# Row maximum of a softmax across partitions: one GpSimd instruction in place of eight small matmuls

## The edit

The maximum is now taken in two parts (the first 8 chunks, then the last 4), each as its scores are ready, and the two are joined. GpSimd's `partition_all_reduce` then takes the maximum across the 125 partitions and leaves it on all of them. The eight small matmuls, VectorE's second reduction and ScalarE's copy of the shift are gone. The weighted values are copied by ScalarE to SBUF (`take_w`), which frees the bank, and VectorE normalises from that copy. VectorE's and ScalarE's queues in a step are reordered.

```diff
+EARLY = 4
 # GpSimd
+            def spread_max(s):
+                pool.wait_ge(max_ready, s + 1)
+                nc.gpsimd.tensor_tensor(held[0:CH, :], row_mx[0:CH, 0:1], row_mx[0:CH, 0:1], ALU.subtract)
+                nc.gpsimd.partition_all_reduce(shift[0:CH, :], row_mx[0:CH, :], channels=CH,
+                                               reduce_op=bass.bass_isa.ReduceOp.max).then_inc(shift_ready, 1)
...
                     probs_lo(s)
                     sums_lo(s)
...
+                    if p < 3 or then != LAST:
+                        spread_max(s + 1)
 # ScalarE
-            def take_shift(s):
-                act.wait_ge(shift_full, s + 1)
-                nc.scalar.activation(shift[0:CH, :]..., banks[0:CH, 0:REP, SPARE:SPARE + TQ], copy)
+            def take_w(s):
+                act.wait_ge(w_full, s + 1)
+                act.wait_ge(w_done, s + 1)
+                nc.scalar.activation(w_sb[:, :], banks[:, W_BANK, 0:2 * R], copy).then_inc(w_taken, 1)
...
-                    take_shift(s)
-                    k_hi_use(s + 1, 0)
-                    exp_use(s, 0)
-                    k_hi_use(s + 1, 1)
-                    exp_use(s, 1)
-                    probs_hi(s, 0)
-                    k_hi_use(s + 1, 2)
-                    exp_use(s, 2)
-                    probs_hi(s, 1)
-                    probs_hi(s, 2)
+                    for j in range(KUSES):
+                        k_hi_use(s + 1, j)
+                        exp_use(s, j)
+                        probs_hi(s, j)
                     if p % 2 == 1:
                         sums_hi(s)
+                        if p == 1 or then != LAST:
+                            take_w(s)
...
+                    take_w(s)      # even steps, after the copies of the values
 # VectorE
             def max_use(s):
-                dve.wait_ge(s_full, s + 1)
-                nc.vector.tensor_reduce(mx[0:CH, :], score.rearrange("p j c r -> p r j c"), AX.XY,
+                for h, (j0, j1) in enumerate(((0, EARLY), (EARLY, SB))):
+                    dve.wait_ge(s_full, 2 * s + (h + 1))
+                    nc.vector.tensor_reduce(mx[0:CH, h * R:(h + 1) * R],
+                                            score[:, j0:j1, :, :].rearrange("p j c r -> p r j c"), AX.XY,
+                                            ALU.max).then_inc(max_half, 1)
+                dve.wait_ge(max_half, 2 * s + 2)
+                nc.vector.tensor_tensor(row_mx[0:CH, :], mx[0:CH, 0:R], mx[0:CH, R:2 * R],
                                         ALU.max).then_inc(max_ready, 1)
-            def neg_max(s): ...
...
-                    for j in range(KUSES):
-                        subtract(s, j)
-                        k_lo_use(s + 1, j)
+                    k_lo_use(s + 1, 0)
+                    subtract(s, 0)
+                    subtract(s, 1)
+                    subtract(s, 2)
+                    k_lo_use(s + 1, 1)
+                    k_lo_use(s + 1, 2)
                     row_sum(s)
...
                     max_use(s + 1)
-                    neg_max(s + 1)
                     out_use(s, b, p)
 # TensorE
-                    if c == TURN_AT and turn:
-                        turn_max(s + 1)
...
                         if q == 1:
-                            pe.wait_ge(w_done, s + 1)
-                        k_use(s + 1, (p + 1) % PAIRS, q, (lambda: spread_max(s)) if q == 0 else None)
+                            pe.wait_ge(w_taken, s + 1)
+                        k_use(s + 1, (p + 1) % PAIRS, q)
```

More of the change, by code:

```diff
@@ L43 @@
 R = REP * TQ
-RH = R // 2
+EARLY = 4
 BANKC = 2
@@ L47 @@
 SPARE = BANKC * R
-PIECE = 64
 VW = 2 * D
@@ L65 @@
 W_BANK, LAST_BANK = 7, 6
-TURN_AT = 9
 V_LATE = (6, 7)
@@ L147, in flamingo_kernel @@
         ident = sb("ident", [128, 128])
-        ones = sb("ones", [128, 128])
-        ident_r = sb("ident_r", [128, 128], F32R)
         ones_r = sb("ones_r", [128, 128], F32R)
-        mx = sb("mx", [128, R], F32R)
-        negmax = sb("negmax", [128, 2], F32R)
+        mx = sb("mx", [128, 2 * R])
+        row_mx = sb("row_mx", [128, R])
         shift = sb("shift", [128, R])
+        held = sb("held", [128, 1])
         rs = sb("rs", [128, R])
@@ L156, in flamingo_kernel @@
         rs_lo = sb("rs_lo", [128, R], F32R)
-        rinv = sb("rinv", [128, R])
+        w_sb = sb("w_sb", [128, 2 * R])
         stats = sb("stats", [128, NT, 6])
@@ L189, in flamingo_kernel @@
         pt_lo = pt[:, NCH * R:2 * NCH * R].rearrange("p (c r) -> p c r", c=NCH)
+        rinv = w_sb[:, R:2 * R]
         score = banks[0:CH, 0:SB, 0:SPARE].rearrange("p j (c r) -> p j c r", c=BANKC)
@@ L237, in flamingo_kernel @@
         ident_ready = sem("ident_ready")
-        ones_set = sem("ones_set")
         consts_ready = sem("consts_ready")
@@ L260, in flamingo_kernel @@
         s_full = sem("s_full")
+        max_half = sem("max_half")
         max_ready = sem("max_ready")
-        maxt_full = sem("maxt_full")
-        negmax_ready = sem("negmax_ready")
-        shift_full = sem("shift_full")
+        w_taken = sem("w_taken")
         shift_ready = sem("shift_ready")
@@ L422, in _ @@
                                     base=0, pattern=[[-1, 128]], channel_multiplier=1).then_inc(ident_ready, 1)
[L423 to L427, removed]
+            nc.gpsimd.memset(ones_r[:, :].bitcast(F32), 1.0).then_inc(consts_ready, 1)
             def lo_part(n, slot, width, hi, lo, rows=128):
@@ L484, in body @@
                     sums_lo(s)
-                    if p != 2:
-                        continue
-                    if then == NEXT_BATCH:
+                    if p == 2 and then == NEXT_BATCH:
                         for q in range(PARTS):
                             ctx_lo(b * PARTS + (L_LOOP[g] + q), PART_SLOT[q], q)
-                    elif then == NEXT_GROUP:
+                    elif p == 2 and then == NEXT_GROUP:
                         lo_part(L_SWITCH, SLOT[L_SWITCH], W4, wk_hi[:, :], wk_lo[:, :])
@@ L494, in body @@
                         lo_part(L_SWITCH + 1 + PARTS, SLOT[L_SWITCH + 1 + PARTS], W4, wv_hi[:, :], wv_lo[:, :])
+                    if p < 3 or then != LAST:
+                        spread_max(s + 1)
             split_q(0, 0, 0)
+            spread_max(0)
             each_step(pool, body)
@@ L583, in split_q @@
                 nc.scalar.activation(qsh3[:, h, :], qo3[:, h, bass.ts(b, TQ)], copy).then_inc(qs_hi_ready, 1)
-            def take_shift(s):
-                act.wait_ge(shift_full, s + 1)
-                nc.scalar.activation(shift[0:CH, :].rearrange("p (h t) -> p h t", h=REP),
-                                     banks[0:CH, 0:REP, SPARE:SPARE + TQ], copy).then_inc(shift_ready, 1)
+            def take_w(s):
+                act.wait_ge(w_full, s + 1)
+                act.wait_ge(w_done, s + 1)
+                nc.scalar.activation(w_sb[:, :], banks[:, W_BANK, 0:2 * R], copy).then_inc(w_taken, 1)
             def exp_use(s, j):
@@ L657, in body @@
                     v_hi_use(v, c, V_LATE)
-                    if c == 4:
-                        take_shift(s)
-                    elif c in (6, 7):
+                    if c in (6, 7):
                         exp_use(s, c - 6)
@@ L672, in _ @@
             split_q(0, 0, False)
+            nc.scalar.activation(w_sb[:, 0:2], qo[:, 0:2], copy).then_inc(w_taken, 1)
             for q in range(KUSES):
@@ L802, in max_use @@
             def max_use(s):
-                dve.wait_ge(s_full, s + 1)
-                nc.vector.tensor_reduce(mx[0:CH, :], score.rearrange("p j c r -> p r j c"), AX.XY,
-                                        ALU.max).then_inc(max_ready, 1)
[L808 to L814, removed]
+                for h, (j0, j1) in enumerate(((0, EARLY), (EARLY, SB))):
[5 more added lines that the diff above has]
+                nc.vector.tensor_tensor(row_mx[0:CH, :], mx[0:CH, 0:R], mx[0:CH, R:2 * R],
+                                        ALU.max).then_inc(max_ready, 1)
             def subtract(s, j):
@@ L821, in subtract @@
                 nc.vector.tensor_tensor(third(j), score[:, j * BANKC:(j + 1) * BANKC, :, :], for_chunks,
-                                        ALU.add).then_inc(sub_done, 1)
+                                        ALU.subtract).then_inc(sub_done, 1)
             def row_sum(s):
@@ L828, in row_sum, with out_use @@
                                         ALU.add).then_inc(rs_ready, 1)
-            def out_use(s, b, p, bank=W_BANK):
-                dve.wait_ge(w_full, s + 1)
-                nc.vector.reciprocal(rinv[:, :], banks[:, bank, R:2 * R]).then_inc(rinv_ready, 1)
+            def out_use(s, b, p, bank=None):
+                if bank is None:
+                    dve.wait_ge(w_taken, s + 2)
+                    src = w_sb[:, :]
+                else:
+                    dve.wait_ge(w_full, s + 1)
+                    src = banks[:, bank, 0:2 * R]
+                nc.vector.reciprocal(rinv, src[:, R:2 * R]).then_inc(rinv_ready, 1)
```

(29 more changed lines are left out.)

## What the kernel has to compute

```python
q = (layernorm(x) @ wq).reshape(8, 56, 32, 128) / sqrt(128)
k = (ctx @ wk).reshape(8, 1500, 8, 128)      # 8 key/value heads, 4 query heads each
v = (ctx @ wv).reshape(8, 1500, 8, 128)
probs = softmax(q @ k.T, axis=-1)            # per query row, over 1500 keys
out = (probs @ v).reshape(8, 56, 4096) @ wo
x = x + tanh(g_xattn) * out
x = x + tanh(g_ffn) * ffn(layernorm(x))
```

## The kernel as it stood

| what | value |
|---|---|
| median of 3 runs | 1947.72 us (1945.66 to 1948.49) |
| time of the profiled execution | 1952.05 us |
| its span | 1950.2 us |
| TensorE busy (matmuls) | 1903.3 us, 98% |
| VectorE busy | 1112.3 us, 57% |
| ScalarE busy | 853.3 us, 44% |
| GpSimd busy | 820.3 us, 42% |

### Profiler output for the unedited kernel

How to read it: one execution, slowest core, us unless ns; L and a number is a source line. 1 busy time by engine, 2 the same in 40 slices (tenths; PEclk the granted TensorE clock), 3 DMA queues, 4 the chain that set the end, 5 groups by cost and what they waited for, 6 DMA issues and landing times.

```text
span 1950.2 us, 32641 instructions
## 1 busy us (share of the span) xinstructions
PE 1903.3 (98%) x13204; PEld 1748.5 (90%) x13204; DVE 1112.3 (57%) x1205; ACT 853.3 (44%) x1373; POOL 820.3 (42%) x459
## 2 busy tenths in 40 slices
PE   7999999999999999999999999999999999998988
PEld 6889999999999999998999999999999999997755
DVE  2136666566565566565665665655665666664455
ACT  3434445353545344544444343544344544443332
POOL 3324435253635253635525263625263634434352
PEclk9999999999999999999999999999999999999988
DMA  4610101010101010103301010101010010103310
GB/s 151 223 43 21 44 0 63 0 63 0 63 0 63 0 63 0 43 11 122 146 1 64 0 63 0 63 0 63 0 63 0 22 41 21 44 1 122 117 32 19
DMA packets 21615, 90.45 MB, mean 46 GB/s; under 512 B 2938, under 2 KB 2938, under 8 KB 19012
## 3 DMA queue, kind: packets, MB, share of 16 engines
q1 hardware_dynamic: 21572, 89.83, 13.4%
HBM read 81.56 MB, written 8.26 MB: 46 GB/s over the span
## 4 chain that ended last, share of the span: by engine, by line
PE 58%; issue 21%; POOL 14%; ACT 3%; DVE 2%; DMA 2%; POOLq 0%; SPq 0%; ACTq 0%; DVEq 0%
PE banks L956 19%; PE banks L958 18%; PE banks L957 18%; POOL pt L463 10%; POOL cx_lo L432 2%; DMA stage<-wq 1%; ACT cx_hi L529 1%; POOL qs_lo L456 1%; PE banks L1069 1%; PE banks L1059 1%; ACT qs_hi L583 0%; DVE mx L805 0%; ACT p_sb L595 0%; ACT pt L600 0%; POOL wv_lo L432 0%
## 5 line engine op out<-in xcount | busy, mean ns | idle before, releaser
L463 POOL TENSOR_TENSOR pt<-p_sb,pt 125x896 fp32r<-125x896 f32 x192 | 414.4, 2173 | 769.2 <-ACT pt L600 769.2
L956 PE MATMUL banks<-wv_hi,cx_hi 128*125 128x256 f32 x1536 | 432.0, 281 | 4.7 <-DVE v_lo L799 4.7
L957 PE MATMUL banks<-wv_lo,cx_hi 128*125 128x256 f32 x1536 | 431.8, 281 | 0.0
L958 PE MATMUL banks<-wv_hi,cx_lo 128*125 128x256 f32 x1536 | 431.2, 281 | 0.0
L956 PE MATMUL banks<-cx_hi,wk_hi 128*128 128x500 f32 (+1 forms) x832 | 332.2, 399 | 0.0
L958 PE MATMUL banks<-cx_hi,wk_lo 128*128 128x500 f32 (+1 forms) x832 | 325.8, 392 | 0.0
L957 PE MATMUL banks<-cx_lo,wk_hi 128*128 128x500 f32 (+1 forms) x832 | 325.0, 391 | 0.0
L799 DVE TENSOR_TENSOR v_lo<-banks,v_hi 125x256 fp32r<-125x256 f32 x384 | 157.9, 423 | 280.3 <-ACT v_hi L575 280.2
L432 POOL TENSOR_TENSOR cx_lo<-stage,cx_hi 128x1000 fp32r<-128x1000 f32 (+2 forms) x105 | 266.2, 2580 | 75.0 <-ACT cx_hi L529 69.2
L956 PEld LDWEIGHTS banks<-wv_hi,cx_hi 128*125 128x125 f32 x1536 | 286.2, 186 | 6.7 <-DVE v_lo L799 5.5
L957 PEld LDWEIGHTS banks<-wv_lo,cx_hi 128*125 128x125 f32 x1536 | 285.8, 186 | 1.3
(11 more groups left out here) (135 smaller groups left out, 3471.3 us busy)
## 6 DMA issues: line engine op xcount, KB each, us to landing
stage<-ctx SPq DMA_DIRECT2D x96, 500.0 KB, 4.3
stage<-wq SPq DMA_DIRECT2D x8, 1024.0 KB
stage<-wo SPq DMA_DIRECT2D x8, 1024.0 KB
q_dram<-qo SPq DMA_DIRECT2D x4, 896.0 KB, 8.2
o_dram<-qo SPq DMA_DIRECT2D x4, 896.0 KB, 3.5
qo<-q_dram SPq DMA_DIRECT2D x4, 896.0 KB, 4.6
qo<-o_dram SPq DMA_DIRECT2D x4, 896.0 KB, 7.0
stage<-wk SPq DMA_DIRECT2D x2, 1024.0 KB
```

The lines of the kernel that those rows point to most:

```text
L463: nc.gpsimd.tensor_tensor(third_of(pt_lo, j), third(j), third_of(pt_hi, j).bitcast(F32), ALU.subtract).then_inc(p_lo_done, 1)
L956: nc.tensor.matmul(dst, ah, bh, start=first, stop=False)
L957: nc.tensor.matmul(dst, ah, bl, start=False, stop=False)
L958: return nc.tensor.matmul(dst, al, bh, start=False, stop=last)
```

## Measured

The kernel now needs 13.9% more time.

The changed kernel took 2216.36 us (median of 4 runs, 2214.56 to 2225.04) against 1948.11 us before: a ratio of 1.1385, 95% interval 1.1351 to 1.1419, so 268 us slower. The profiled execution has a span of 2212.8 us.

A forecast was written before the change was run, and what follows sets the result against it. The prediction took TensorE to bound the attention loop: 1947.7 us less 48 us for removed matmuls plus 10 us of waits, with the reduction hidden, gave about 1910 us, range 1890 to 1985 us.

The forecast's parts named there:

- The bound: Attention loop: TensorE, busy for 98% of the span, sets the time, so the change is worth what it takes off TensorE.
- The matmuls taken off TensorE: In each of 64 steps, removing eight small matmuls saves an estimated 0.75 us, 48 us in all.
- waits behind ScalarE's new order: Odd steps: key copies queue on ScalarE; TensorE waits some 0.3 us for keys in 32 steps, 10 us given back.
- The price of the reduction: GpSimd's reduction across 125 partitions: seven halvings at a plain pass's 0.66 us make 4.6 us.
- The room: Between the row maximum near 878 and the first subtraction at 884.5, up to about 6 us of reduction is hidden.
- The slower way that the prediction named: Reduction of 8 us or more: each microsecond beyond 6 returns in nearly every step, 2038 us; chance of slower 0.35.

## Review

### Why the prediction was wrong

**Main cause.** For the reduction across partitions GpSimd's sequencer changes the engine's configuration (entries named MODIFY_POOL_CONFIG in the profile), and changes it again for the next ordinary instruction, in every step. GpSimd stood idle for 6.6 us ahead of a reduction of 0.99 us and for 7.0 us behind it, with the reduction 14.6 us in all, and its other work waited meanwhile. With a plain copy in the reduction's place and all else of the change kept, the kernel took 1905.67 us, not 2216.36; with the reduction alone added to the kernel before, its result unused, 2239.34 us, not 1948.59. Of the 311 us by which the span with the reduction is longer than that with the copy, TensorE stood still for 244 us, most of it waiting for query remainders that GpSimd had not made, and lost 67 us because it then ran the same matmuls at a lower clock.

**The bound.** That TensorE sets the time, so that the change is worth what it takes off TensorE, was right of the kernel before (98% busy). Behind the change it no longer held in odd steps. There GpSimd's own sequence is 0.2 (a small instruction that waits for the maximum) + 5.9 (way in) + 1.0 + 7.0 (way out) + 0.7 (query remainders) + 6.4 (three remainders of the probabilities) + 0.7 (of the row sums) = 21.9 us, where TensorE had needed 17.7 us. What set the step was a ring, in which GpSimd also waited 1 to 2 us for the next maximum: in one odd step the small instruction, the way in, the reduction, the way out, the query remainders, the scores that waited for them and the rest of the next maximum took 0.2 + 6.0 + 1.0 + 7.1 + 0.7 + 5.7 + 2.3 = 23.0 us. Odd steps went to about 23 us, and to about 27.5 us where the way in took 8 to 10 us. In even steps, of 34 us, the same work of GpSimd is nearly hidden (+0.9 us). GpSimd's busy share, 42% before and 40% after, shows none of this, since the change-overs are not counted as busy.

**The matmuls taken off TensorE.** The prediction had 48 us for the eight small matmuls a step, less 10 us for waits behind ScalarE's new order, which gave 1910 us. With the plain copy the kernel took 1905.67 us, 45 us less than before. So this part held: TensorE was busy 1903.3 - 1851.6 = 51.7 us less, 0.81 us a step where 0.75 had been estimated. The 10 us were not given back where they were expected: TensorE waited in all 0.3 us for remainders of keys, and 17.8 us for remainders of values, against 5.6 us before.

**The price of the reduction: the step that failed.** I put seven halvings at the price of a plain pass, 4.6 us, and set that against some 6 us of room. The reduction itself was cheaper than that, 0.99 us. The change-over was mis-sized: I had none in the sum, and named a dearer start of the new instruction only in the sentence on the slower way. It measured 6.6 us on the way in and 7.0 us on the way out. Two reductions in a row showed that it is paid per change and not per reduction: the second followed 0.91 us behind the first with no gap.

**The room: the second error.** I asked only how late the maximum could come. I did not ask what stands behind the reduction in GpSimd's queue, nor how much GpSimd can do in an odd step. The query remainders stood there, and TensorE waited 211.1 us for them. Yet their place is not the whole cause: with them split ahead of the reduction the kernel took 2197.44 us, only 19 us less, because the waits moved to remainders of keys, values and probabilities. The 6 us of room themselves were read at the start of an odd step and hold only there: with the plain copy the maximum was complete 6.1 us ahead of the first subtraction of an odd step, but 3.4 us ahead of that of an even step.

**The slower way that the prediction named.** A late maximum was to give back each microsecond beyond 6 in nearly every step, 2038 us for a reduction of 8 us. (By the same figures 7 us gives 1974 us, already slower than before, and does not just cancel the gain.) Way in and reduction took 6.6 + 1.0 = 7.6 us, for which this rule gives 1910 + 64 x 1.6 = 2012 us, an estimate 204 us short of what was measured. So the direction was named, but not the path: the loss lies in the odd steps, and it came as well where the maximum was on time and only GpSimd's queue stood still (2239.34 us).

**The clock.** In one odd step the scores ran at a granted clock of 0.53 for their first 4.5 us, nearly all of it at the lower of the two levels (1.2 GHz), after TensorE had waited 8.17 us, and took 6.0 us; before they ran at 1.00 (2.4 GHz) and took 3.9 us. The other odd steps agree: from the first to the last start the scores took 3.8 us in all of them before, and 5.5 to 7.0 us after, 67 us more over 31 odd steps. That is what TensorE's busy time says too (1918.7 us for the 12692 matmuls, 1851.6 us with the plain copy). Filling the wait with small matmuls did not keep the clock up: the granted clock fell to 0.50 during 80 of them, which took 14.90 us, and the kernel took 2397.53 us.

The Trainium skill states, in "GPSIMD Engine Reference", section "Instruction dispatch", that code for loadable instructions can be brought in by a ModifyPoolConfig, and that the first call to a freshly loaded kernel pays about 6 us which the profile does not show as an instruction. This trace agrees in size: the way in, with such entries at its start, takes 5.6 to 6.5 us in most steps; the trace shows that price at each of 64 reductions, and another 7.0 us for the way back. That code is brought in is the skill's account; the runs here show the entries and the gaps, not what fills them. The DMA queues for instructions moved 45 packets in the changed kernel and 43 in the kernel before, so no load at each change shows there.

### What to carry to other kernels

Before an instruction of another kind goes onto GpSimd, ask what runs before and behind it there: here each change to the reduction and back kept the engine for 14.6 us, though it worked for one. Count that against the shortest stretch in which the engine has other work, not against its mean share. Two remedies follow from this, neither of them tried here: put what others wait for on an engine that does not change over, or do several such reductions in one change, since the second of two cost no gap. An added instruction whose result nobody reads is a cheap way to price what it does to its queue.

### What the runs showed that was not expected

- The reduction of 125x224 across partitions takes GpSimd 0.99 us; a plain pass of the same size takes it 0.66 us with two inputs and 0.37 us as a copy.
- The way in took 5.6 to 6.5 us in most steps and 8.3 to 9.7 us in nearly every fourth. Loads from memory ran during all 14 of these (DMA share 0.51 to 0.71), and hardly any during 46 of the other 50 (0.01 or less). But one way in of 5.86 us had a DMA share of 0.39. That the load lengthens it was not tried.
- Where 80 small matmuls of 64 columns filled TensorE's wait, the granted clock was 1.00 in the 2.2 us of waiting ahead of them and in their first 1.5 us, fell to 0.50 (1.2 GHz) while they ran on without a break, stayed there through most of the scores behind them (0.51 from 1452 to 1456 us), and was 1.00 (2.4 GHz) again from 1456 us.
